# Low parts of keys and queries, and residual additions, on VectorE instead of GpSimd

### Which function is being tuned?

```python
def xattn(q, k, v):                       # b x 256 x 512
    qh, kh, vh = (t.reshape(b * 8, 32, 512) for t in (q, k, v))
    qk = einsum('bdm,bdn->bmn', qh, kh) / sqrt(32)
    return einsum('bmn,bcn->bcm', softmax(qk), vh).reshape(b, 256, 512)

x = x + tanh(g_xattn) * xattn(layernorm(x), ctx, ctx)
x = x + tanh(g_ffn) * ffn(layernorm(x))   # 6 routed experts of 256 and a shared part of 512
```

### What was edited?

The low key part and the low query part of groups 1 to 3 become pieces of their own in the list (`lowK`, `lowQ`), at the ends of slots 2, 15, 27 and 4, 24, 41, and run on VectorE. The residual addition `xa = rb + xa` of groups 0 to 2 runs on VectorE as that of group 3 did. GpSimd's later stack pieces wait for its `nb1` multiplication instead of the low parts.

```diff
+LOWK_AT = (2, 15, 27)
+LOWQ_AT = (4, 24, 41)
...
             slots[PREP_AT[g - 1]].insert(0, ("prep", g))
+            slots[LOWK_AT[g - 1]].append(("lowK", g))
+            slots[LOWQ_AT[g - 1]].append(("lowQ", g))
...  # GpSimd, stat1 and prep
-                        pool.wait_ge(kh_rdy, g + 1)
-                        gp.tensor_tensor(to[:, KL, :], ct[:, g, :], to[:, KH, :].bitcast(F32), ALU.subtract)\
-                            .then_inc(k_rdy, 1)
-                        before = (k_rdy, g)
-                elif kind == "prep":
-                    g = piece[1]
-                    to = prep[g % 2]
-                    if g > 0:
-                        pool.wait_ge(qh_rdy, g + 1)
-                        gp.tensor_tensor(to[:, QL, :], normed(g)[:], to[:, QH, :].bitcast(F32), ALU.subtract).then_inc(q_rdy, 1)
-                        before = (q_rdy, g)
+                        before = (ln1_nb, g)
...  # GpSimd
-                elif kind == "resid" and piece[1] < G - 1:
-                    g = piece[1]
-                    pool.wait_ge(*y_done(g))
-                    gp.tensor_tensor(xa[:, g, :], rb[:], xa[:, g, :], ALU.add).then_inc(x2_rdy, 1)
...  # VectorE
+                elif kind == "lowK":
+                    g = piece[1]
+                    dve.wait_ge(kh_rdy, g + 1)
+                    v.tensor_tensor(prep[g % 2][:, KL, :], ct[:, g, :], prep[g % 2][:, KH, :].bitcast(F32), ALU.subtract)\
+                        .then_inc(k_rdy, 1)
+                elif kind == "lowQ":
+                    g = piece[1]
+                    dve.wait_ge(qh_rdy, g + 1)
+                    v.tensor_tensor(prep[g % 2][:, QL, :], normed(g)[:], prep[g % 2][:, QH, :].bitcast(F32), ALU.subtract)\
+                        .then_inc(q_rdy, 1)
...  # VectorE, resid
-                    if g == G - 1:
-                        dve.wait_ge(*y_done(g))
-                        v.tensor_tensor(xa[:, g, :], rb[:], xa[:, g, :], ALU.add).then_inc(x2_rdy, 1)
+                    dve.wait_ge(*y_done(g))
+                    v.tensor_tensor(xa[:, g, :], rb[:], xa[:, g, :], ALU.add).then_inc(x2_rdy, 1)
```

### What does the profiler show before the change?

How to read it: one execution, slowest core, us unless ns; L and a number is a source line. 1 busy time by engine, 2 the same in 40 slices (tenths; PEclk the granted TensorE clock), 3 DMA queues, 4 the chain that set the end, 5 groups by cost and what they waited for, 6 DMA issues and landing times.

```text
span 219.1 us, 3031 instructions; the slowest of 8 cores (215.7 to 219.1 us)
## 1 busy us (share of the span) xinstructions
PE 209.8 (96%) x1021; PEld 150.0 (68%) x1023; DVE 110.9 (51%) x208; ACT 104.1 (47%) x181; POOL 141.6 (65%) x135
## 2 busy tenths in 40 slices
PE   7979699999999999999999999999999999999994
PEld 2546453664565533879788888888888888888882
DVE  3699482867596712643973854314314414414405
ACT  4697673876777785656623421323323323323000
POOL 5288988487778979546579398566566566576010
PEclk9999958999999999999999999999999999999999
DMA  6456753654846327999951120010020020000005
GB/s 123 131 102 124 186 127 76 123 125 120 177 90 166 99 96 234 277 328 305 309 180 22 30 48 3 0 48 0 0 51 0 0 48 0 3 0 0 0 0 191
DMA packets 17890, 21.60 MB, mean 99 GB/s; under 512 B 4354, under 2 KB 10526, under 8 KB 17876
## 3 DMA queue, kind: packets, MB, share of 16 engines
q1 hardware_dynamic: 17876, 21.41, 37.5%
HBM read 14.99 MB, written 1.06 MB: 73 GB/s over the span
## 4 chain that ended last, share of the span: by engine, by line
PE 88%; DVE 3%; POOL 3%; issue 2%; DMA 2%; ACT 1%; ACTq 0%; POOLq 0%
PE ps_s L879 8%; PE ps_s L880 7%; PE ps_s L881 7%; PE ps_s L941 7%; PE ps_t L952 7%; PE ps_v L964 7%; PE ps_t L879 6%; PE ps_t L880 6%; PE ps_t L881 6%; PE ps_d L977 4%; PE ps_v L903 4%; DMA arena<-negmax 2%; PE ps_v L881 2%; PE ps_v L880 2%; PE ps_v L879 2%
## 5 line engine op out<-in xcount | busy, mean ns | idle before, releaser
L762 DVE TENSOR_REDUCE negmax<-ps_s 128x1 fp32r<-128x512 f32 x64 | 41.1, 685 | 18.1 <-PE ps_s L941 17.8
L570 POOL TENSOR_TENSOR arena<-probs,arena 128x512 fp32r<-128x512 f32 x30 | 39.1, 1306 | 14.0 <-ACT arena L689 14.0
L689 ACT ACTIVATE arena<-probs 128x512 fp32r<-128x512 f32 x30 | 18.9, 632 | 55.7 <-PE ps_s L881 33.0
L643 ACT ACTIVATE probs<-ps_t 128x512 f32<-128x512 f32 x64 | 35.8, 597 | 14.8 <-PE ps_t L952 14.0
L575 POOL TENSOR_TENSOR arena<-hv,arena 128x512 fp32r<-128x512 f32 x16 | 21.0, 1313 | 25.5 <-DVE arena L866 25.5
L941 PE MATMUL ps_s<-arena 96*128 96x512 f32 x64 | 30.8, 503 | 1.8 <-POOL arena L537 1.0
L952 PE MATMUL ps_t<-arena 97*128 97x512 f32 x64 | 28.5, 461 | 2.2 <-DMA arena<-negmax 1.7
L941 PEld LDWEIGHTS ps_s<-arena 96*128 96x128 f32 x64 | 19.6, 311 | 11.3 <-issue 5.0
L548 POOL TENSOR_TENSOR sdn_raw<-probs 128x512 f32<-128x512 f32 x16 | 20.4, 1277 | 7.4 <-ACT probs L643 6.8
L879 PE MATMUL ps_t<-xt,arena 128*128 128x512 f32 (+1 forms) x64 | 23.5, 367 | 0.1
L879 PE MATMUL ps_s<-xt,arena 128*128 128x512 f32 (+1 forms) x64 | 23.4, 366 | 0.1
(11 more groups left out here) (170 smaller groups left out, 379.0 us busy)
## 6 DMA issues: line engine op xcount, KB each, us to landing
arena<-arena SPq DMA_DIRECT2D x12, 256.0 KB, 3.8
probs<-in_L_ffn_Wgate SPq DMA_DIRECT2D x5, 512.0 KB, 9.7
probs<-in_L_ffn_Wup SPq DMA_DIRECT2D x5, 512.0 KB, 10.6
probs<-in_L_ffn_Wdown SPq DMA_DIRECT2D x5, 512.0 KB, 11.5
arena<-arena SPq DMA_DIRECT2D x12, 128.0 KB, 3.7
wb<-w_rows SPq DMA_DIRECT2D x5, 256.0 KB, 3.3
xa<-in_x SPq DMA_DIRECT2D x4, 256.0 KB, 3.6
ct<-in_ctx SPq DMA_DIRECT2D x4, 256.0 KB, 4.0
```

Source lines behind the costliest of these rows:

```text
L570: gp.tensor_tensor(shaped(w_slot(u)[:, 1, :], src), src, shaped(w_slot(u)[:, 0, :], src).bitcast(F32), ALU.subtract).then_inc(wlo_rdy, 1)
L643: nc.scalar.activation(probs[:, g % 2, h % HG, c, :], ps_t[c % 2][:], ACT.Exp).then_inc(t_free, 1)
L762: v.tensor_reduce(negmax[:, h % HG, c:c + 1], ps_s[(h * NC + c) % NS][:], axis=AX.X, op=ALU.max, negate=True).then_inc(nm_rdy, 1)
```

### What were the times without the change?

| | |
|---|---|
| measured time | 221.43 us (221.05 to 221.74) |
| profiled execution | 220.92 us; span of its slowest core 219.1 us |
| spans of the 8 cores | 215.7 to 219.1 us, mean granted clock 1.000 to 0.983 |
| busy, TensorE / VectorE / ScalarE / GpSimd | 209.8 / 110.9 / 104.1 / 141.6 us |
| VectorE busy, 10 to 20 us | 9.38 us |
| VectorE busy, each 10 us from 40 to 80 us | 7.65, 6.08, 7.73, 5.63 us |
| granted clock, 20 to 30 and 30 to 40 us | 0.88 and 0.78, elsewhere to 130 us 1.00 |
| GpSimd: low key part, low query part, residual addition | 1273, 1278, 1279 ns each |

### Did it help?

Run time went up by 1.2%.

The changed kernel takes 224.56 us (median of four runs, 222.67 to 224.75) against 221.45 us before (221.05 to 221.74): ratio 1.012, 95% interval 1.0087 to 1.0153, so about 2.7 us slower by the ratio and 3.1 by the medians. The profiled execution took 224.54 us; its slowest core, number 1, spans 222.7 us, and the other seven 219.5 to 220.0 us. Before, the eight cores spanned 215.7 to 219.1 us.

The account below looks back on a forecast made before the run. TensorE, busy for 96% of the span, was taken to bound the kernel. A 1.7 us delay through VectorE's queue, with 0 for the other moved work, gave 221.4 + 1.7 = 223.1 us; predicted 223.0 us, range 221.1 to 224.7.

Parts of the forecast that it names:

- The 1.0 us for GpSimd would be freed but not won: First heads: TensorE's 1.0 us of waits for GpSimd's low parts isn't won, since VectorE now releases those scores.
- The other side's hope: Shift row at 22.51 us lands faster than 4.0 us, or clock dips less: 220.2 us; faster by over 0.3%: 0.20.
- VectorE waits for the rounded query, and reaches the maximum of slot 5 2.1 us late: VectorE, slots 2 to 5: two 0.69 us subtractions plus a wait; slot 5's maximum ends at 16.1, not 14.05 us.
- the wait I had counted: VectorE, after slot 4's maximum: 0.7 us wait for group 1's rounded query, which ScalarE finishes at 14.81 us.
- Everything moves by 1.7 us from the shift row of head 2 on: From the shift row at 18.07 us to TensorE's wait ending at 26.54: all moves by about 1.7 us.
- TensorE has no slack behind, so all of it reaches the end: After the wait ending at 26.54 us: TensorE can't win back the 1.7 us, giving 221.4 + 1.7 = 223.1 us.
- The residual additions and the parts of groups 2 and 3 cost 0: Three residual additions and the parts of groups 2 and 3 fall where VectorE is 55 to 77% busy: 0 us.

### Why was the prediction right, and where it was off?

- **Forecast and result.** Slower by 1.7 us (223.0 to 223.1, range 221.1 to 224.7) was forecast; it is slower by about 2.7 us (224.56 us, ratio 1.012, 1.0087 to 1.0153). The direction and the first half of the mechanism held: VectorE's queue takes over from GpSimd what holds up the scores, and the first heads run late. How this lateness gets into the time was wrong, and two things that were not in the sum make up the time. That it lies in the range is in part luck.
- **Main cause.** Two subtractions, the low key and query parts of group 1, moved into VectorE's queue where it was full with the row maxima that release the scores and the shift rows (the transfers of a head's four maxima). With these two alone put back on GpSimd the kernel took 222.57 us (ratio 1.0022), so about 1.0 of the 1.2% goes with them; moved alone, they cost 0.5% (ratio 1.0052). TensorE got two new waits for maxima, 1.19 and 0.67 us, the shift rows of heads 2 and 3 left at 20.64 and 24.79 us instead of 18.07 and 22.51, and the granted clock fell around these waits on all eight cores, between 12 and 24 us. In the profiled execution one core then has a second fall, from 30 to 39 us, and sets the time: 222.7 us, with the others at 219.5 to 220.0. All profiled cores with two falls have a mean granted clock under 0.98 over their span, and nearly all with one have more; the executions without a profile are told apart by that below.
- **The 1.0 us for GpSimd would be freed but not won.** Held: TensorE no longer waits for GpSimd at all, and waits for VectorE instead. The other side's hope, a faster landing of the shift row of head 3, did not come true: 4.0 us from issue to the score that waits for it, before and after.
- **VectorE waits for the rounded query, and reaches the maximum of slot 5 2.1 us late.** The place was right, the way there was not. I had the key part at its own 0.69 us, ending at 12.9; it took 1.74 and ended at 13.85, since a GpSimd subtraction ran beside it. With one of its operands in PSUM it took 0.68 us at the same spot. The query part behind it hardly moved by that (from 14.97 to 14.91 us), because VectorE then stood 0.77 us for ScalarE, the wait I had counted. Either one or the other fills the same gap. Whether the time gains by it is not shown (ratio 1.0085, 1.0054 to 1.0115, which overlaps that of the change). The Trainium skill, "SBUF — State Buffer", section "Who interferes with whom", says that a VectorE instruction with two inputs in SBUF contends with a GpSimd instruction that reads SBUF, that the port pair they share is an exclusive lock, and that issue order decides who blocks. By that rule, the trace agrees to 0.14 us: GpSimd began at 12.03 us, VectorE at 12.11; GpSimd's 1.27 us and then VectorE's own 0.69 would end at 13.99, and VectorE ended at 13.85.
- **Everything moves by 1.7 us from the shift row of head 2 on.** This term was too small: on core 6, which set the time before, the shift row of head 3 moved from 22.51 to 24.55 us, 2.0 us, and that of head 2 from 18.07 to 20.71, 2.6 us. I had counted with matmuls at full clock, and the clock fell to 0.5 after TensorE's new waits. With dummy matmuls in those waits the row of head 2 came 2.39 us after that of head 1 instead of 3.13, so about 0.7 us of it is the clock's.
- **TensorE has no slack behind, so all of it reaches the end.** This step failed. The old wait for a shift row, 1.69 us, was followed by a fall of the clock on half the cores; after the change most cores have theirs earlier, while TensorE waits for VectorE anyway, and keep 1.00 where it counted (heads 5 to 6 in 4.65 us instead of 5.98 on core 6). So the lateness reaches the end on the cores that had no fall before, 215.7 to 217.6 us, and these don't set the time; core 6 went from 219.1 to 219.8 us only. The median core span is 219.6 us in the four runs of the changed kernel and 218.7 in 40 runs of the kernel before, 0.9 us more; the median of the slowest core is 222.75 and 219.95, 2.8 us more. With the residual additions back on GpSimd and all low parts on VectorE, the three executions without a core under a mean clock of 0.98 took 221.45 to 221.71 us, as before (221.53); the seven with such a core took 223.09 to 224.50. In the profiled one of these the row of head 2 left at 19.95 to 20.72 us, against 16.99 to 18.07 before, and the cores with one fall still span 218.0 to 219.6 us. What sets the time of the changed kernel is a core on which the clock falls twice, at 15 to 21 and again from 30 us, which the prediction did not have.
- **The residual additions and the parts of groups 2 and 3 cost 0.** This step failed for the additions. VectorE's average load of 55 to 77% was no guide to the slot they fall in: the addition of group 0 stands right before three maxima, costs 0.69 us there, and a score waits 0.40 us behind it. From the shift row of head 8 to that of head 9 it is 5.22 us with it and 4.49 without, and the difference is 0.7 us or more on every core compared. With the two parts of group 1 put back this way still takes 5.21 us, and a ratio of 1.0022 stays. The parts of group 2 don't even fall in the stretch that was averaged, 40 to 80 us: they ran at 24.26 us, where VectorE was busy for 3.00 of 3.00 us and the key part took 1.57 us beside GpSimd, and at 33 us. With those of groups 2 and 3 put back the ratio is 1.0048, and its interval ends at 1.0085, just below the 1.0087 where that of the change begins; so they are probably not free either, by a way that is not shown.
- **What is open.** The parts of group 1 alone on VectorE give a ratio of 1.0052, the rest alone 1.0022, both 1.012. The difference goes with how often an execution has a core under a mean clock of 0.98: 5 of 40 before, 1 of 10 with group 1 put back, 6 of 9 with group 1 alone, 3 of 7 and 7 of 10 with the parts of groups 2 and 3 or the additions put back, and 4 of 4 for the whole change. Why one core falls a second time and the next does not, and which of the smaller parts makes it likelier, these few runs don't show: the ratios with the additions (1.0077) and with the low parts of groups 2 and 3 (1.0048) put back have intervals that overlap each other.

### What carries over to other kernels?

Before work is moved to an engine that is less busy on average, read the timeline of the very slot it lands in: here one 0.7 us addition ahead of maxima that release the scores cost its full length on a VectorE busy for 51% of the span, while GpSimd, 65% busy, had held up TensorE for only 1.0 us. A late start is not yet a late end: ask what the time-setting core loses, and whether it had that loss before in another place. Work with two operands in SBUF on VectorE is costed beside what GpSimd does at that moment, and then by what VectorE would wait for next, since one delay may hide the other. With eight cores, ask of a new wait of TensorE not only how long it is but whether the clock falls behind it, and look at the slowest core, not the median.

### What did the hardware show that was not expected?

- A VectorE subtraction of 128x512 with both operands in SBUF took 0.68 us alone and 1.74 beside a GpSimd subtraction that had begun 0.08 us before. GpSimd's pair took 2.94 us beside it, and 2.61 us where VectorE read one operand from PSUM.
- Around TensorE's waits of 1.19 and 0.67 us that end at 14.51 and 16.40 us on core 1 the granted clock fell to about 0.5 on all eight cores; eight dummy matmuls in those waits held it at 1.00, and the fall came about 12 us later, on all eight, behind a 2.7 us wait for a transfer on the slowest.
- In these runs a fall of the clock was cheap while VectorE held up TensorE and dear where TensorE was the limit. The early one made the way from head 1 to head 2 0.7 us longer (3.13 against 2.39 us), and without it the shift row of head 3 left only 0.3 us earlier; the one at 27 to 35 us made the way from head 5 to head 6 1.3 us longer (5.98 against 4.65 us on core 6). With the dummy matmuls, which put every core's fall there, the median core spanned 221.65 us in four runs, against 219.6 with the fall at 12 to 24 us. From the end of the wait for the shift row to the row of head 6 it is 10.04 us on core 3 there (29.03 to 39.07), and 7.90 in the changed kernel (28.55 to 36.45).
